# Two 16-head self-attention layers: turning the probabilities on TensorE, and values projected per head with zeroed weights

### What does this kernel compute?

```python
# layer 8 (L2_attn): 16 heads of 8 channels, keys and values from a latent of 32
kv = (x @ Wkv_down + bkv_down) @ Wkv_up + bkv_up          # k, v = split per head
att = softmax(rope(q) @ rope(k).T / sqrt(8) + distance_bias)
out = att @ v + 0.2 * sigmoid(q @ mean(k)) * mean(v)
x = x + out @ Wo + bo
# layer 11 (L3_attn): dense 16 heads of 8 channels, and one sparse head
ctx = softmax(q @ k.T / sqrt(8)) @ v                      # q, k, v = src @ in_proj_w.T + in_proj_b
dense_output = ctx @ out_proj_w.T + out_proj_b
aw = softmax((src @ Qp_w.T + Qp_b) @ (src @ Kp_w.T + Kp_b).T / 8)
sparse_output = renormalized(top_6(aw)) @ (src @ Vp_w.T + Vp_b)
fused = sig * dense_output + (1.0 - sig) * sparse_output
x = layernorm(src + fused)
x = layernorm(x + relu(x @ ff1_w.T + ff1_b) @ ff2_w.T + ff2_b)   # added to the residual stream
```

### What does the change do?

In both layers TensorE turns the probabilities in four 128x128 transposes per tile, and ScalarE copies them from the bank to an SBUF tile of 512 columns. The values are projected once per place of a head within its group of four, with weights in which the columns of the other heads are zero, so that the result lies in the form in which it is applied; ScalarE copies it (own_v). A tile is then applied with 16 matmuls of 32 columns, and its sums are made by 4 matmuls of 128. The bias of the values is multiplied by the output weights once and added to the output bias. In the eleventh layer the projections of the next round use banks 2 and 3 in two pairs, since banks 0 and 1 take the turned probabilities; their place and that of the value matmuls in TensorE's order move.

```diff
+    def make_weights(self, e, weights):
+        own = self.own_weights
+        e.memset(own[:, :], 0.0)
+        e.drain()
+        for m in range(4):
+            e.tensor_copy(own[:, m * P:(m + 1) * P].rearrange("p (g m j) -> p m g j", g=4, m=4)[:, m],
+                          weights.rearrange("p (g m j) -> p m g j", g=4, m=4)[:, m])
+        e.drain().then_inc(self.own_weights_made.up(), 1)
+
+    def values_pe(self, e, bank, tokens):
+        self.own_weights_made.wait_ge(e, 1)
+        for b in range(BPT):
+            for m in range(4):
+                i = e.matmul(bank[32 * m:32 * m + 32, b * P:(b + 1) * P], tokens[:, b * SEQ:(b + 1) * SEQ], self.own_weights[:, m * P:(m + 1) * P],
+                             start=True, stop=True, tile_position=(0, 32 * m))
+        return i
+
+    def softmax_act(self, e, j):
+        s = self.s[j % len(self.s)]
+        self.s_ready.wait_ge(e, j + 1)
+        e.activation(s[:, :], s[:, :], ACT.Exp, scale=self.scale).then_inc(self.s_exped.up(), 1)
+
+    def turn_pe(self, e, j):
+        bank, s = self.bank[self.turn_banks[j % len(self.turn_banks)]], self.s[j % len(self.s)]
+        self.s_exped.wait_ge(e, j + 1)
+        self.pT_ready.wait_ge(e, j - len(self.turn_banks) + 1)
+        for g in range(4):
+            i = e.transpose(bank[:, g * P:(g + 1) * P], s[:, g * P:(g + 1) * P], self.ident[:, :])
+        i.then_inc(self.turned.up(), 1)
+
+    def turn_act(self, e, j):
+        self.turned.wait_ge(e, j + 1)
+        self.applied.wait_ge(e, j - 1)
+        e.copy(self.pT[j % 2][:, :], self.bank[self.turn_banks[j % len(self.turn_banks)]][:, :]).then_inc(self.pT_ready.up(), 1)
+
+    def apply_pe(self, e, j, values):
+        bank, pT = self.bank[self.out_banks[j % len(self.out_banks)]], self.pT[j % 2]
+        self.own_made.wait_ge(e, 1)
+        self.pT_ready.wait_ge(e, j + 1)
+        self.out_ready.wait_ge(e, j - len(self.out_banks) + 1)
+        for b in range(BPT):
+            for g in range(4):
+                e.matmul(bank[32 * g:32 * g + 32, b * SEQ:(b + 1) * SEQ], values[:, b * P + 32 * g:b * P + 32 * g + 32],
+                         pT[:, g * P + b * SEQ:g * P + (b + 1) * SEQ], start=True, stop=True, tile_position=(0, 32 * g))
+        for g in range(4):
+            i = e.matmul(bank[32 * g:32 * g + 32, P:2 * P], self.ones[:, :], pT[:, g * P:(g + 1) * P], start=True, stop=True, tile_position=(0, 32 * g))
+        i.then_inc(self.applied.up(), 1)
+
+    def out_dve(self, e, j, out):
+        bank, sm = self.bank[self.out_banks[j % len(self.out_banks)]], self.sum[j % 2]
+        self.applied.wait_ge(e, j + 1)
+        e.reciprocal(sm[:, :], bank[:, P:2 * P])
+        e.drain()
+        e.tensor_tensor(out, bank[:, 0:P], sm[:, :], ALU.mult).then_inc(self.out_ready.up(), 1)
+
+
...
-    def turn_dve(self, e, j):
-        pT, s = self.pT[j % 2], self.s[j % len(self.s)][:, :].rearrange("p (h q) -> p h q", h=H)
-        self.pool_made.wait_ge(e, 1)
-        self.s_exped.wait_ge(e, j + 1)
-        self.applied.wait_ge(e, j - 1)
-        for b in range(BPT):
-            e.transpose(pT[:, :].rearrange("p (h b q) -> p b h q", h=H, b=BPT)[b * SEQ:(b + 1) * SEQ, b], s[b * SEQ:(b + 1) * SEQ])
-        e.drain().then_inc(self.pT_ready.up(), 1)
-
...
         self.halves_made.wait_ge(e, 1)
         e.matmul(bank[4][:, 0:1], self.perm[:, :], self.b_q[:, :], start=True, stop=True)
         e.matmul(bank[4][:, 1:2], self.perm[:, :], self.b_k[:, :], start=True, stop=True).then_inc(self.b_turned.up(), 1)
+        e.matmul(bank[7][:, 0:P], self.bv_col[:, 0:1].to_broadcast([P, P]), self.Wo[:, :], start=True, stop=True).then_inc(self.b_v_out.up(), 1)
...
@@ -2322,20 +2365,26 @@
             if phase == 2:
                 lat = self.lat[r]
                 self.lat_ready.wait_ge(e, t + 1)
+                self.own_ready.wait_ge(e, t)
+                attn.values_pe(e, bank[2], lat).then_inc(self.own_mm.up(), 1)
                 self.k_rot.wait_ge(e, t)
+                self.gate_ready.wait_ge(e, t - 5)
                 e.matmul(bank[1][:, 0:P], self.Wk[:, :], lat[:, :], start=True, stop=True)
                 e.matmul(bank[1][:, P:2 * P], self.Wks[:, :], lat[:, :], start=True, stop=True)
-                e.matmul(bank[1][:, 3 * P:4 * P], self.Wv[:, :], lat[:, :], start=True, stop=True)
-                e.matmul(bank[1][:, 2 * P:3 * P], lat[:, :], self.Wv[:, :], start=True, stop=True).then_inc(self.kv_mm.up(), 1)
+                e.matmul(bank[1][:, 2 * P:3 * P], self.Wv[:, :], lat[:, :], start=True, stop=True).then_inc(self.kv_mm.up(), 1)
             if phase == 5:
                 self.q_ready.wait_ge(e, t + 1)
                 attn.scores_pe(e, t, self.q[r][:, :])
+            if phase == self.TURN:
+                attn.turn_pe(e, t)
             if phase == 7:
                 self.ga_ready.wait_ge(e, t + 1)
                 self.gate_ready.wait_ge(e, t)
-                e.matmul(bank[2][:, 0:P], attn.same_head[:, :], self.gate[r][:, :], start=True, stop=True).then_inc(self.gate_mm.up(), 1)
+                self.k_rot.wait_ge(e, min(t + 5, NT))
+                e.matmul(bank[1][:, 3 * P:4 * P], attn.same_head[:, :], self.gate[r][:, :], start=True, stop=True).then_inc(self.gate_mm.up(), 1)
             if phase == 8:
-                attn.apply_pe(e, t, self.v4[r][:, :])
+                self.own_ready.wait_ge(e, t + 1)
+                attn.apply_pe(e, t, self.own_v[r])
             if phase == 10:
                 self.oT_ready.wait_ge(e, t + 1)
                 self.bo_added.wait_ge(e, t)
...
             if phase == 6:
                 attn.softmax_act(e, t)
+            if phase == 3:
+                self.own_mm.wait_ge(e, t + 1)
+                attn.applied.wait_ge(e, t - self.RING + 1)
+                e.copy(self.own_v[r][:, :], self.bank[2][:, :]).then_inc(self.own_ready.up(), 1)
+            if phase == self.TURN:
+                attn.turn_act(e, t)
             if phase == 7:
                 self.gate_mm.wait_ge(e, t + 1)
...
@@ -2386,10 +2443,8 @@
                 self.rotary(e, self.q[r], self.b_q, self.qs[r], self.b_qs, bank[0]).then_inc(self.q_rot.up(), 1)
             if phase == 3:
                 self.kv_mm.wait_ge(e, t + 1)
-                attn.applied.wait_ge(e, back)
-                e.tensor_tensor(attn.own_columns(self.v4[r][:, :]), bank[1][:, 2 * P:3 * P].rearrange("p (r m j) -> p m r j", r=4, m=4),
-                                self.bv[:, :].rearrange("p (r m j) -> p m r j", r=4, m=4), ALU.add)
-                e.tensor_reduce(self.mem[r][:, BPT:2 * BPT], bank[1][:, 3 * P:4 * P].rearrange("p (b q) -> p b q", q=SEQ), AX.X, ALU.add)
+                self.gate_ready.wait_ge(e, t - 4)
...
@@ -2406,8 +2461,6 @@
                                        ALU.mult, ALU.mult).then_inc(self.ga_ready.up(), 1)
             if phase == 6:
                 attn.softmax_dve(e, t)
-            if phase == 7:
-                attn.turn_dve(e, t)
             if phase == 8:
                 self.gate_ready.wait_ge(e, t + 1)
                 e.scalar_tensor_tensor(bq(self.gate[r]), bq(self.gate[r]), 1.0, per_batch(self.mem[r][:, BPT:2 * BPT]), ALU.add, ALU.mult)
...
@@ -2437,9 +2490,9 @@
     def pool(self, e):
         attn, X = self.attn, self.prog.X
         attn.make_pool(e)
-        for t in self.v4:
-            e.memset(t[:, :], 0.0)
-        e.drain().then_inc(self.v4_made.up(), 1)
+        attn.make_own(e)
+        self.weights_wait(e)
+        attn.make_weights(e, self.Wv[:, :])
         for t, phase, r in self.each((11, 4, 3, 1)):
             if phase == 1:
...
@@ -2588,32 +2626,50 @@
                 self.turn_x1(e, m)
                 self.hidden(e, m)
                 self.outward(e, m)
-            if r + 1 < N:
-                self.project(e, r + 1)
             if r < N:
-                for s in range(4):
-                    if s == 3:
-                        self.sparse_output(e, r)
-                    attn.apply_pe(e, 4 * r + s, self.v4[:, s * attn.V4:(s + 1) * attn.V4])
+                own = lambda s: self.own_v[:, s * 512:(s + 1) * 512]
+                attn.s_ready.wait_ge(e, 4 * r + 4)
+                attn.turn_pe(e, 4 * r)
+                attn.turn_pe(e, 4 * r + 1)
+                if r + 1 < N:
+                    self.project(e, r + 1, 0)
+                self.own_ready.wait_ge(e, 4 * r + 4)
+                attn.apply_pe(e, 4 * r, own(0))
+                attn.turn_pe(e, 4 * r + 2)
+                attn.apply_pe(e, 4 * r + 1, own(1))
+                attn.turn_pe(e, 4 * r + 3)
+                if r + 1 < N:
+                    self.project(e, r + 1, 2)
+                attn.apply_pe(e, 4 * r + 2, own(2))
+                self.sparse_output(e, r)
+                attn.apply_pe(e, 4 * r + 3, own(3))
                 self.dense_output(e, r)
 
...
+    def project(self, e, r, first):
+        R = self.R
+        for n, left in enumerate((self.inT[:, 0:P], self.inT[:, P:2 * P], self.QKT[:, 0:R], self.QKT[:, R:2 * R])):
```

(173 more changed lines are left out.)

76 lines of the change are left out of this document (28 added, 48 removed).

### Where does the old version spend its time?

How to read it: one execution, slowest core, us unless ns; L and a number is a source line. 1 busy time by engine, 2 the same in 40 slices (tenths; PEclk the granted TensorE clock), 3 DMA queues, 4 the chain that set the end, 5 groups by cost and what they waited for, 6 DMA issues and landing times.

```text
span 3391.0 us, 63920 instructions
## 1 busy us (share of the span) xinstructions
PE 2942.6 (87%) x23725; PEld 1904.6 (56%) x23725; DVE 1912.2 (56%) x5990; ACT 1322.0 (39%) x3605; POOL 692.7 (20%) x1534
## 2 busy tenths in 40 slices
PE   8999977787988977987678886657999999999899
PEld 7888855555467755665445664443444444444465
DVE  6777765555156666669866665884333233332544
ACT  4555553332257752244375775121112111121221
POOL 2444410000057740033204554000000000000000
PEclk9999998898999998887788998788999999999999
DMA  4111100000021110210022113003000000000000
GB/s 124 48 49 45 48 16 1 1 1 1 4 52 43 42 33 3 58 50 1 10 46 57 35 35 136 2 1 123 1 1 1 1 1 1 1 1 1 1 1 13
DMA packets 160875, 91.95 MB, mean 27 GB/s; under 512 B 76147, under 2 KB 157814, under 8 KB 159478
## 3 DMA queue, kind: packets, MB, share of 16 engines
q1 hardware_dynamic: 160566, 87.87, 9.5%
HBM read 84.15 MB, written 3.67 MB: 26 GB/s over the span
## 4 chain that ended last, share of the span: by engine, by line
PE 41%; DVE 10%; POOL 8%; issue 8%; POOLq 3%; DVEq 2%; ACT 2%; ACTq 0%
PE banks L3181 22%; POOL probs L1190 5%; POOLq L1191 2%; PE banks L3597 2%; PE banks L3588 2%; DVE pT L2240 2%; PE banks L3586 2%; PE banks L1585 2%; PE banks L3242 1%; ACT inner L2964 1%; POOL qbd L1164 1%; PE banks L1823 1%; PE banks L3236 1%; PE banks L1814 1%; PE banks L1816 1%
## 5 line engine op out<-in xcount | busy, mean ns | idle before, releaser
L1190 POOL TENSOR_SCALAR probs<-probs,rinv 128x257 f32<-128x257 f32 x512 | 236.8, 482 | 172.2 <-DVE rinv L1086 172.0
L995 ACT ACTIVATE probs<-probs,nbias 128x257 f32<-128x257 f32 x512 | 254.7, 507 | 0.0
L3181 PE MATMUL banks<-Wn,hT 128*64 128x512 f32 x1024 | 226.7, 595 | 0.0
L3181 PE MATMUL banks<-Wz,hT 128*64 128x256 f32 x2048 | 226.4, 379 | 0.0
L3181 PE MATMUL banks<-Wr,hT 128*64 128x512 f32 x1024 | 225.2, 592 | 0.0
L3447 POOL COPY rb<-hT 128x512 f32<-128x512 f32 x32 | 35.8, 1117 | 824.0 <-ACT hT L3254 798.9
L905 PE MATMUL banks<-ident,probs 128*128 128x128 f32 x1024 | 140.7, 281 | 64.1 <-POOLq L1191 64.0
L3181 PEld LDWEIGHTS banks<-Wz,hT 128*64 128x64 f32 x2048 | 147.0, 137 | 87.7 <-issue 18.3
L3421 DVE TENSOR_TENSOR pr<-hb,banks 128x512 f32<-128x512 f32 x32 | 22.0, 687 | 299.0 <-PE banks L3236 299.0
L905 PEld LDWEIGHTS banks<-ident,probs 128*128 128x128 f32 x1024 | 110.3, 141 | 94.9 <-POOLq L1191 81.7
L701 POOL TENSOR_SCALAR probs<-probs,rinv 128x257 f32<-128x257 f32 x256 | 120.1, 482 | 205.8 <-DVE rinv L641 205.2
(11 more groups left out here) (622 smaller groups left out, 6792.4 us busy)
## 6 DMA issues: line engine op xcount, KB each, us to landing
kvT<-in_ctx_T SPq DMA_DIRECT2D x192, 128.5 KB
kv<-in_ctx SPq DMA_DIRECT2D x64, 128.0 KB
kv<-in_ctx SPq DMA_DIRECT2D x32, 256.0 KB
W<-in_L_ffn_W SPq DMA_DIRECT2D x64, 64.0 KB, 2.1
Wr<-in_L_ffn_w_hh_T SPq DMA_DIRECT2D x1, 4096.0 KB
Wn<-in_L_ffn_w_hh_T SPq DMA_DIRECT2D x1, 4096.0 KB
Wz<-in_L_ffn_w_hh_T SPq DMA_DIRECT2D x1, 4096.0 KB
v_last<-v_last SPq DMA_DIRECT2D x192, 8.0 KB, 1.6
```

Of the source, the lines that this page charges most:

```text
L995: i = e.activation(s, s, ACT.Exp, bias=self.nbias[v][:, r:r + 1], scale=self.scale, accum_out=self.rows_sum[v][:, r:r + 1])
L1190: e.tensor_scalar(s, s, self.rinv[v][:, r:r + 1], 1.0, ALU.mult, ALU.mult)
L3181: mm = e.matmul(self.bank[b][hf * BATCH:(hf + 1) * BATCH, 0:n], lhs, rhs, start=start, stop=stop, tile_position=(0, hf * BATCH))
```

### How fast was the old version?

| | before |
|---|---|
| time, median of 3 runs | 3389.75 us (3389.12 to 3404.72) |
| the profiled execution: time, and its span | 3392.68 us, span 3391.0 us |
| busy in the span: TensorE | 2942.6 us (87%) |
| VectorE | 1912.2 us (56%) |
| ScalarE | 1322.0 us (39%) |
| GpSimd | 692.7 us (20%) |
| eighth layer, first to last instruction, about | 1492 to 1690 us |
| eleventh layer, about | 2090 to 2320 us |

### Faster or slower?

Faster: a run takes 2.3% less time than it did.

The changed kernel takes 3317.77 us (median of 4 runs, 3312.65 to 3318.88) against 3391.35 us (median of 4 runs, 3389.12 to 3404.72): a ratio of 0.9772, 95% interval 0.9744 to 0.98. It is faster by 73.6 us where 86 us were predicted, and lies inside the range of 3275 to 3340 us.

What follows compares the result with a forecast made beforehand. VectorE was taken to pace the eighth layer, and its turns to lie on the eleventh's path. Savings of 42 us and 44 us, together 86 us, gave about 3304 us, range 3275 to 3340.

Steps and rivals of the forecast that it cites:

- VectorE sets the pace of the eighth layer, 2.8 us a tile: Eighth layer: VectorE, busy 93.46 of 100 us, paces tiles at 10.8 us; four turns of 0.70 us leave it.
- The pace becomes about 8.2 us, set by VectorE and TensorE together; 2.6 us for 16 tiles, 42 us: Eighth layer: a tile goes from 10.8 to about 8.2 us, saving 2.6 us on each of 16 tiles, 42 us.
- TensorE was taken to stay at 7.9 us a tile: Eighth layer: shorter applications offset added zero-weight projections and four turns of 0.29 us, leaving TensorE near 7.9 us a tile.
- its added projection was priced at 1.8 us: Eighth layer: projecting values with zeroed weights costs TensorE 1.8 us a tile, from 17.6 us per 312 records.
- 11 us a round in the eleventh layer, 44 us; TensorE's turns run beside VectorE's second norm, so little comes back: Eleventh layer: VectorE's turns, 22.4 us in two rounds, leave the path; 11 us for each of four rounds, 44 us.
- TensorE becomes the pacer in both layers, at the lower clock, 3410 us: Rival, both layers: many small matmuls cost 3 us a tile, 15 us a round extra; near 3410 us; slower given 0.03.

### Why was the prediction right, and where its sizes were off?

**The main cause.** VectorE's turns of the probabilities set the pace of both layers, and the change took them off VectorE. The kernel before, with only its four VectorE turns of a tile left out (0.70 us each), fell from 193.9 to 150.8 us in the eighth layer and from 231.2 to 203.6 us in the eleventh, 70.7 us in all, though TensorE still made its long applications. In the eleventh layer that leaves 9.9 of the 37.5 us to the rest of the change, the shorter applications among it (VectorE waited 13.8 us in all for the long ones and 4.7 us for the short ones); no run takes this remainder apart. The changed kernel with the same turns made on an unused tile rose from 145.0 to 185.2 and from 193.7 to 230.4 us, and as a whole to 3388.52 us, where the kernel before took 3404.41 us on that chip. That TensorE's shorter applications were the gain is thereby refuted as the main reason: they stayed in this kernel, and most of the gain was gone.

**"VectorE sets the pace of the eighth layer, 2.8 us a tile": right.** The forecast took the four turns of a tile off VectorE's pace. A steady step, from one division by the sums (RECIPROCAL) to the next, was 10.69 us, and without the turns 7.92 us:

```profile
1582.94 0.94 DVE L2257 RECIPROCAL sum<-banks 128x128 f32<-128x128 f32 x1
1593.63 0.94 DVE L2257 RECIPROCAL sum<-banks 128x128 f32<-128x128 f32 x1
```

```profile
1562.20 0.94 DVE L2255 RECIPROCAL sum<-banks 128x128 f32<-128x128 f32 x1
1570.12 0.94 DVE L2255 RECIPROCAL sum<-banks 128x128 f32<-128x128 f32 x1
```

The first pair is the timeline of the kernel before, the second that of the kernel without turns. The rest of the change (turns and projections on TensorE, copies on ScalarE, no bias addition), with VectorE's old order, made the step 7.51 us, and the new order 6.80 us.

**"The pace becomes about 8.2 us, set by VectorE and TensorE together; 2.6 us for 16 tiles, 42 us": too slow a pace, taken too many times; 48.9 us were gained.** The step became 6.80 us, in which VectorE's timeline shows no wait: VectorE alone sets the pace. TensorE was taken to stay at 7.9 us a tile, since its added projection was priced at 1.8 us from rows in which the granted clock was 0.76 of full speed, between its levels of 1.2 and 2.4 GHz. It took 1.08 us, the granted clock in the steady window was 0.93 instead of 0.76, and TensorE was busy for about 6 us a step (52.64 us in 60, a step being 6.80 us). And a gain was overlooked: VectorE's product of gate and memory, with both inputs in SBUF, had begun, in the steady steps, while GpSimd masked the keys and was held until that ended, 1.00 us instead of 0.29. The change moves it behind other work, where GpSimd is idle. With the product alone put back, the step was 7.51 us and the layer 155.2 us. The Trainium skill, page "SBUF — State Buffer", section "SBUF: two separate sides", states that a VectorE operation with two SBUF inputs and a GpSimd operation that reads SBUF exclude each other for the whole instruction; the trace agrees, the product ending 0.14 us after the mask.

That 42 us still came near 48.9 is partly luck, two errors against each other. A step shorter by 3.89 us, taken sixteen times, would be 62 us. But the saving starts only with the first division, 48.2 us after the layer's start where it was 46.0 before (41.9 in the kernel before without its turns). The seven steps behind it gained 27.5 us, and the last eight, in which the pipeline empties, 23.6 us. In the stretch up to the first division TensorE, with the added projections, is busy nearly all the time at a low granted clock (first the kernel before, then the changed one); that this holds the start back is likely, but no run shows it:

```profile
1494.10:1540.00 45.90, 38.32 (x217) 26.86 (x218) 33.59 (x103) 21.52 (x77) 24.40 (x33) 0.63 0.07 5
```

```profile
1503.50:1551.70 48.20, 46.43 (x376) 31.72 (x380) 24.98 (x90) 24.57 (x82) 18.00 (x31) 0.54 0.07 5
```

**"11 us a round in the eleventh layer, 44 us; TensorE's turns run beside VectorE's second norm, so little comes back": right in kind, 6.5 us too much.** 37.5 us were gained. TensorE's turns did run beside VectorE's work, two of a round's four beside the norm. What was not counted is ScalarE, which computes the root of that norm: its four copies of turned probabilities now stand ahead of the root, and the second pair of the next round's projections, which stood ahead of it before as well, comes later. And the old turn that stood between the two halves of the norm on VectorE, and hid the root, is gone. In the kernel before, the table load lay ahead of the variance, and the root ended within the turn:

```profile
2164.93 1.28 ACT L290 ACT_TABLE_LOAD   x1
2169.11 0.21 ACT L290 ACTIVATE rstd<-rstd 128x4 f32<-128x4 f32 x1 [2.90 <-DVE rstd L286]
```

```profile
2168.98 2.84 DVE L2240 STREAM_TRANSPOSE pT<-s 32x512 f32<-32x512 f32 x4
2171.94 0.18 DVE L294 RECIPROCAL rstd<-rstd 128x4 f32<-128x4 f32 x1
```

ScalarE's timeline of the changed kernel:

```profile
2118.38 0.59 ACT L2214 COPY pT<-banks 128x512 f32<-128x512 f32 x1 [0.55 <-PE banks L2208]
2119.61 0.59 ACT L2214 COPY pT<-banks 128x512 f32<-128x512 f32 x1 [0.65 <-PE banks L2208]
2120.62 0.68 ACT L2779 ACTIVATE QT<-banks,b_Q 64x512 f32<-64x512 f32 x1 [0.42 <-PE banks L2654]
2121.48 0.68 ACT L2779 ACTIVATE KT<-banks,b_K 64x512 f32<-64x512 f32 x1 [0.17 <-PE banks L2654]
2122.18 1.28 ACT L291 ACT_TABLE_LOAD   x1
2123.47 0.21 ACT L291 ACTIVATE rstd<-rstd 128x4 f32<-128x4 f32 x1
```

VectorE had the variance ready at 2119.83 us and waited 3.88 us for the root, 1.28 us of it the table load. Over the layer such waits grew from 1.4 to 14.5 us. With the root moved ahead of the later copies they fell to 4.9 us and the layer to 188.0 us, a gain of 43.2 us over the kernel before, close to the 44 that were forecast. That closeness too is partly luck: other terms that the forecast left out, named next, stand against each other. The first round, which has no second norm, also has nothing for the turns to run beside: VectorE waits there for applied values (4.7 us in two waits). Against that, a wait of 10.6 us for GpSimd to clear the values' buffer at the layer's start is gone, with 5.9 us for the first value matmuls in its place.

**Why 73.6 us and not 86.** The two changed layers gave 86.4 us in the profiled executions. The other layers, with unchanged code, took about 12 us more in the changed kernel's execution than in that of the kernel before, 9.7 us of it in the second layer. This layer took 374.0 to 394.9 us in the six profiled executions, at granted clocks from 0.95 down to 0.88; kernels that have the change, and differ only in an order within the eighth or the eleventh layer, stand at both ends. So no run shows that the change itself makes it longer. Why its clock differs stays open.

**"TensorE becomes the pacer in both layers, at the lower clock, 3410 us": did not come, save perhaps at the eighth layer's start.** In the steady eighth layer TensorE is busy for 88% of the time and VectorE for 92%. They are close, but the granted clock was 0.93 with the shorter step rather than 0.76. At the layer's start, at a granted clock of 0.54, TensorE is busy for 46.4 of 48.2 us, and the first division comes 2.2 us later than before.

### What carries over to other kernels?

Price a move between engines step by step in the layer where it acts: here the busiest engine's row (four turns at 0.70 us for each of 16 tiles, 44.8 us) came within 2 us of what leaving out the turns alone gave in the eighth layer (43.1 us). Do not take a steady step's whole saving for every tile: 3.89 us a step would have been 62 us, and the filling and emptying of the pipeline left 48.9. Then walk through the queue of the engine that receives the work, and ask what stands behind it: 0.2 us of square root behind four copies and a table load cost VectorE up to 3.9 us a round. Where an operation of VectorE is longer than its twins of the same shape, look at what GpSimd does at that moment; here its place in the order alone was worth 0.71 us of a step of 7.51.

### What was not expected of the hardware?

- A product of 128x128 on VectorE with both inputs in SBUF takes 0.29 us alone and 1.00 us when it begins during GpSimd's masking, ending within 0.14 us of it.
- The same instructions of the second layer take 374.0 to 394.9 us in different executions, with granted clocks of 0.95 to 0.88. That is 20.9 us, more than a quarter of the 73.6 us that this change gained, in a part that it does not touch.
- ScalarE's table load and root follow each other without a gap: the load starts at 2122.18 us and takes 1.28 us, the root starts at 2123.47 us. The Trainium skill, page "ScalarE: Activation LUTs", section "What ACT_TABLE_LOAD costs", gives 1283 ns for the load, as here, and a drain of 1380 ns besides, which these rows do not show.
